# Delta stage of a fused two-layer block: triangular blocks of 16 instead of 32, and other engines and orders around them

**Trace summary.** The page is one execution under the profiler, slowest core; times in us unless marked ns, Lnnn a source line. Parts: engine busy times, 40 slices in busy tenths (PEclk is TensorE's granted clock), DMA queues, the critical chain, the costliest instruction groups (busy, mean ns, idle before and its releaser), DMA issues. The chain is left out here.

```text
span 700.2 us, 7606 instructions; the slowest of 8 cores (686.7 to 700.2 us)
## 1 busy us (share of the span) xinstructions
PE 503.9 (72%) x2794; PEld 375.3 (54%) x2794; DVE 374.7 (54%) x783; ACT 250.5 (36%) x402; POOL 232.6 (33%) x137
## 2 busy tenths in 40 slices
PE   7438846874749760772687358776679999999977
PEld 4213212353537640752575357675557888888862
DVE  1766662254655898788643833438255535443340
ACT  2515485610556540241221113130363545542022
POOL 2672818750078370070002000106085353100420
PEclk9756565595688995595788759998788999999999
DMA  4783000002401102600110010020153923000000
GB/s 106 217 174 124 0 1 0 2 0 31 140 0 33 24 21 46 200 3 0 23 31 1 0 16 1 1 82 1 50 179 96 323 68 74 20 0 1 1 1 30
DMA packets 37527, 37.20 MB, mean 53 GB/s; under 512 B 21943, under 2 KB 28514, under 8 KB 37490
## 3 DMA queue, kind: packets, MB, share of 16 engines
q1 hardware_dynamic: 37122, 36.14, 18.0%
q10 hardware_dynamic: 368, 0.59, 0.3%
HBM read 31.04 MB, written 5.24 MB: 52 GB/s over the span
## 5 line engine op out<-in xcount | busy, mean ns | idle before, releaser
L1181 POOL TENSOR_TENSOR ro<-osum,minus_half 128x8 f32<-128x8 f32 x4 | 7.5, 1882 | 188.3 <-DVE osum L1599 188.3
L674 DVE TENSOR_REDUCE maxima<-scores 128x2 f32<-128x1024 f32 x32 | 37.7, 1218 | 35.2 <-PE scores L726 35.2
L1540 DVE SCALAR_TENSOR_TENSOR ytmp<-yrow,mblk 128x2 f32<-128x2 f32 (+30 forms) x124 | 50.5, 407 | 4.4 <-DVE resid L1633 0.2
L615 ACT ACTIVATE probs<-scoresT 128x512 f32<-128x512 f32 x64 | 34.9, 595 | 46.3 <-PE scoresT L751 44.9
L751 PE MATMUL scoresT<-qstack,kstack 49*128 49x512 f32 x64 | 29.1, 687 | 29.5 <-ACT probs L615 19.7
L2238 DVE SCALAR_TENSOR_TENSOR pre<-m_ups,b,up 128x512 f32<-128x512 f32 (+1 forms) x27 | 20.1, 745 | 45.3 <-ACT up L2149 45.0
L751 PEld LDWEIGHTS scoresT<-qstack,kstack 49*128 49x128 f32 x64 | 12.7, 274 | 47.6 <-ACT probs L615 29.2
L2149 ACT ACTIVATE up<-m_ups,b 128x512 f32<-128x512 f32 (+1 forms) x27 | 18.5, 685 | 52.6 <-PE m_ups L2312 52.6
L1775 PE MATMUL g_tri<-T,room 32*32 32x32 f32 x128 | 4.3, 237 | 44.7 <-DVE T L1554 30.3
L1542 DVE TENSOR_REDUCE yrow<-ytmp 128x1 f32<-128x2 f32 (+30 forms) x124 | 31.9, 257 | 4.3
L1234 ACT ACTIVATE qkvg<-g_front 128x512 f32<-128x512 f32 x32 | 18.7, 596 | 40.7 <-DVE O L1607 20.7
(11 more groups left out here) (370 smaller groups left out, 1449.3 us busy)
## 6 DMA issues: line engine op xcount, KB each, us to landing
qkvg<-in_w SPq DMA_DIRECT2D x9, 704.0 KB, 7.5
w<-in_w2a SPq DMA_DIRECT2D x9, 256.0 KB
staged<-qk_hi SPq DMA_DIRECT2D x8, 256.0 KB, 5.4
mblk<-g_blocks SPq DMA_DIRECT2D x16, 128.0 KB, 2.7
room<-in_fwd SPq DMA_DIRECT2D x1, 2048.0 KB, 10.5
inv<-in_inv SPq DMA_DIRECT2D x1, 2048.0 KB, 15.5
staged<-qk_lo SPq DMA_DIRECT2D x4, 256.0 KB, 5.9
room<-in_Wk SPq DMA_DIRECT2D x1, 1024.0 KB, 13.2
```

The costliest lines, as they stand in the source:

```text
L615: act.activation(probs[:, n % RING, i, :], scoresT[:, i % 2, :], ACT.Exp, scale=0.25)\
L674: dve.tensor_reduce(maxima[:, t, 2 * p:2 * p + 2], scores[:, 2 * (u % 2):2 * (u % 2) + 2, :], AXX, ALU.max).then_inc(score_free, 1)
L1540: inv(dve, dve.scalar_tensor_tensor(out=ytmp[:, 0:r, 0:n], in0=yrow[:, 0:r, 0:n], scalar=-1.0, in1=column, op0=ALU.mult, op1=ALU.mult))
```

**Old kernel.**

| | before |
|---|---|
| time, median of 3 runs | 706.75 us (704.84 to 710.73) |
| span of the profiled execution, slowest core (core 3) | 700.2 us |
| spans of the 8 cores | 686.7 to 700.2 us |
| granted TensorE clock, mean of a core | 0.801 to 0.815 |
| PE busy | 503.9 us (72%) |
| DVE (VectorE) busy | 374.7 us (54%) |
| ACT (ScalarE) busy | 250.5 us (36%) |
| POOL (GpSimd) busy | 232.6 us (33%) |

**Task.**

```python
q = l2norm(silu(h @ Wq)); k = l2norm(silu(h @ Wk)); v = silu(h @ Wv)      # 8 heads of 128
beta = sigmoid(h @ Wb); alpha = exp(-exp(A_log) * softplus(h @ Wa + dt_bias))

def step(Sst, inp):
    q_t, k_t, v_t, a_t, b_t = inp
    Sst = Sst * a_t[..., None, None]
    kv = jnp.einsum('bhd,bhde->bhe', k_t, Sst)
    delta = (v_t - kv) * b_t[..., None]
    Sst = Sst + jnp.einsum('bhd,bhe->bhde', k_t, delta)
    o_t = jnp.einsum('bhd,bhde->bhe', q_t, Sst) * scale
    return (Sst, o_t)

o = rms_norm(o) * o_norm_w * silu(h @ Wg);  x = x + o.reshape(b, s, H * DV) @ Wo
x = x + square(relu(rms_norm(x) @ W_fc)) @ W_proj
```

**Patch.**

- The diagonal blocks inverted on VectorE are 16 wide instead of 32: 15 steps of two instructions, each row on its own partition, with the block's rows fetched broadcast to its 16 partitions; the inverted rows no longer go through memory. One level (16 to 32) is added on TensorE, with a copy on ScalarE and a subtraction, transposes and copies on VectorE.
- GpSimd keeps the roots, some clearing and the making of two constants. Decay inputs, scaling of keys and values and the two weight cuts go to VectorE; the decay mask becomes one more product, of a large negative triangle and the identity, added on TensorE ahead of the exponential; the output norm's weight becomes a scale of ScalarE's copy instead of a product over Wo.
- The store of the taps is issued in the delta stage, from a buffer of its own, and waited for ahead of the first fetch of blocks into that buffer.
- The orders on TensorE, ScalarE and VectorE are new.

```diff
-    def store(self, sp, taps):
-        sp.wait_ge(self.gathered, self.ROUNDS)
-        to = taps.rearrange("(a b) (i j g) -> j a b i g", b=LB, i=2, j=4)
...
+    def store(self, sp):
         for j in range(4):
             for i in range(2):
-                sp.dma_start(to[j, :, :, i, :], self.taps[LA * j:LA * (j + 1), :, i, :]).then_inc(self.stored, 16)
-        sp.wait_ge(self.stored, 8 * 16)
-
...
-            tables.store(sp, taps)
 
         @block.gpsimd
...
-            sp.dma_start(yinit[:, :, :], w["yinit"]).then_inc(masks_in, 16)
+            sp.dma_start(halves[:, :], w["halves"]).then_inc(masks_in, 16)
+            sp.dma_start(unit[:, :], w["unit"]).then_inc(masks_in, 16)
             sp.dma_start(onw[:, :], w["onw"].rearrange("o e -> e o")).then_inc(masks_in, 16)
+            tap_store.store(sp)
+
+            def store_blocks(t):
+                sp.wait_ge(mp_done, t + 1)
+                for b in range(B16):
+                    sp.dma_start(blocks[t, b, :, :, :], mps[t % KEPT][sixteen(b), :, 0, sixteen(b)])\
+                      .then_inc(blocks_out, 16)
 
             def fetch_blocks(t):
-                sp.wait_ge(mp_done, t + 1)
-                for b in range(4):
-                    sp.dma_start(blocks[t, :, b, :, :].rearrange("h j i -> j h i"),
-                                 mps[t % KEPT][diagonal(b), :, 0, diagonal(b)]).then_inc(blocks_out, 16)
-                sp.wait_ge(blocks_out, (t + 1) * 4 * 16)
-                if t >= 2:
-                    sp.wait_ge(rows_done, t - 1)
-                for par in range(4):
-                    sp.dma_start(mblk[diagonal(par), t % 2, :, :], blocks[t, :, :, :, :].rearrange("h b j i -> (h b) j i"))\
-                      .then_inc(blocks_in[t % 2], 16)
-
-            def place_rows(t):
-                sp.wait_ge(rows_done, t + 1)
-                across = rows[t, :, :, :, :].rearrange("h b (s q) i -> (h b) s q i", q=4)
-                for par in range(4):
-                    sp.dma_start(across[:, :, par, :], yrow[diagonal(par), :, :]).then_inc(rows_out, 16)
-                sp.wait_ge(rows_out, (t + 1) * 4 * 16)
+                sp.wait_ge(blocks_out, (t + 1) * B16 * 16)
                 if t == 0:
-                    sp.wait_ge(zeros_done, 1)
-                if t >= 2:
-                    for k in range(G):
-                        stb[k].wait_full(sp, ("W", t - 2, k))
-                for b in range(4):
-                    sp.dma_start(Y[diagonal(b), t % 2, :, diagonal(b)],
-                                 rows[t, :, b, :, :].rearrange("h r i -> r h i")).then_inc(rows_in, 16)
-
+                    tap_store.wait(sp)
+                else:
+                    sp.wait_ge(solved, t)
+                for b in range(B16):
+                    sp.dma_start(across[sixteen(b), :, :, :], blocks[t, b, :, :, :].partition_broadcast(N16))\
+                      .then_inc(blocks_in, 16)
+
+            store_blocks(0)
             fetch_blocks(0)
+            store_blocks(1)
             fetch_blocks(1)
-            place_rows(0)
-            fetch_blocks(2)
             for f in range(2):
                 fb[f].wait_full(sp, ("proj", Q_, last, f))
             for k, (to, name) in enumerate(((wo, "Wo"), (wfc, "Wfc"), (wproj, "Wproj"))):
                 sp.dma_start(to[:, :, :], w[name].rearrange("(c p) n -> p c n", p=P)).then_inc(late_in[k], 16)
-            place_rows(1)
-            place_rows(2)
-            fetch_blocks(3)
-            place_rows(3)
+            for t in range(2, NT):
+                store_blocks(t)
+                fetch_blocks(t)
             sp.wait_ge(r_done, last)
             for k in range(G):
...
             pool.wait_ge(ln_asked, 1)
             pool.tensor_tensor(rs[:, :, :], var[:, :, :], minus_half[:, 0:2, 0:NT], ALU.pow).then_inc(ln_done, 1)
-            cut_rest(pool, V_, 3)
-            decay_rates(0)
+            pool.memset(Y[:, :, :, :], 0.0)
+            pool.memset(T64[:, :, :], 0.0)
+            pool.memset(Z[:, :, :], 0.0).then_inc(zeros_done, 1)
+            pool.tensor_copy(eye4[:, :].rearrange("p (h e) -> p h e", h=HG),
+                             ident[:, :].unsqueeze(1).broadcast_to([P, HG, P])).then_inc(mask_done, 1)
+            pool.wait_ge(weights_in, IN)
+            pool.tensor_tensor(below_f[:, :], ident[:, :], upto[:, :], ALU.subtract).then_inc(mask_done, 1)
+            pool.wait_ge(mask_done, 2)
+            pool.tensor_scalar(below[:, :], below_f[:, :], 2.0 ** 14, None, ALU.mult).then_inc(mask_done, 1)
             pool.wait_ge(opb_done, 1)
+            key_root(0)
+            key_root(1)
             pool.tensor_tensor(root_b[:, :, :], opb[:, :, :], minus_half[:, :, :], ALU.pow).then_inc(root_b_done, 1)
-            pool.wait_ge(root_b_done, 1)
-            key_root(0)
-            pool.memset(Y[:, :, :, :], 0.0)
-            pool.memset(T64[:, :, :], 0.0).then_inc(zeros_done, 1)
-            key_root(1)
-            mask_decay(0)
-            decay_rates(1)
-            cut_rest(pool, G_, 4)
             key_root(2)
-            decayed_keys(0)
...
             key_root(3)
-            decayed_keys(1)
-            mask_decay(2)
-            decay_rates(3)
-            decayed_keys(2)
-            scaled_values(0)
             for t in range(NT):
                 output_root(t)
-                if t < last:
-                    scaled_values(t + 1)
-                if t == 0:
-                    mask_decay(3)
-                    decayed_keys(3)
-                    pool.wait_ge(late_in[0], 16)
-                    pool.wait_ge(masks_in, 2 * 16)
-                    pool.tensor_scalar(wo[:, :, :], wo[:, :, :], onw[:, 0:1], None, ALU.mult).then_inc(wo_scaled, 1)
...
+            def level_a16(t):
+                if t == 0:
+                    act.wait_ge(zeros_done, 1)
+                    act.wait_ge(masks_in, 3 * 16)
+                bank, h = of_tri(("a16", t))
+                h.wait_full(act, ("a16", t))
+                act.activation(Z[:, :, 0:N16], narrow(bank, N16), ACT.Copy, scale=halves[:, 1:2]).then_inc(h.free, 1)
+
             def level_a32(t):
+                act.wait_ge(turned, t + 1)
+                for p in range(2):
+                    act.activation(T64[diagonal(p), :, diagonal(p)], Tc[diagonal(p), :, :], ACT.Copy)
                 bank, h = of_tri(("a32", t))
                 h.wait_full(act, ("a32", t))
                 for p in (1, 3):
...
-                    act.activation(heads(ogT, k), split(front[:, k, :]), ACT.Copy).then_inc(fb[k].free, 1)
+                    act.activation(heads(ogT, k), split(front[:, k, :]), ACT.Copy, scale=onw[:, 0:1])\
+                       .then_inc(fb[k].free, 1)
 
...
             def decayed_products(t):
-                dve.wait_ge(E_done, t + 1)
+                for k in range(G):
+                    of_tri(("decay", t, k))[1].wait_emptied(dve, ("decay", t, k))
                 for i in range(4):
                     bank, h = of_tri(("mp", t, i))
...
-            def start_rows(t):
+            def solve(t):
+                if t == 0:
+                    dve.wait_ge(masks_in, 3 * 16)
+                inv(dve, dve.tensor_copy(Y16[:, :, :], unit[:, :].unsqueeze(1).broadcast_to([P, GH, N16])))
+                dve.wait_ge(blocks_in, (t + 1) * B16 * 16)
+                for n in range(N16 - 1):
+                    right = slice(n + 1, N16)
+                    shape = [P, GH, N16 - 1 - n]
+                    inv(dve, dve.tensor_tensor(step[:, :, right], across[:, n, :, right],
+                                               Y16[:, :, n:n + 1].broadcast_to(shape), ALU.mult))
+                    ins = dve.tensor_tensor(Y16[:, :, right], Y16[:, :, right], step[:, :, right], ALU.subtract)
+                    inv(dve, ins)
+                dve.sem_inc(solved, 1)
+
+            def spread_blocks(t):
                 if t > 0:
-                    dve.wait_ge(rows_out, t * 4 * 16)
-                else:
-                    dve.wait_ge(masks_in, 2 * 16)
-                dve.tensor_copy(yrow[:, :, :], yinit[:, :, :])
-                dve.wait_ge(blocks_in[t % 2], (t // 2 + 1) * 4 * 16)
-                inv(dve, dve.memset(mblk[:, t % 2, :, :].rearrange("p j i -> p (j i)")[:, 0:N32 * N32:N32 + 1], -1.0))
-
-            def solve_rows(t, first, end):
-
-                for i in range(first, end):
-                    n, r = i + 1, i // 4 + 1
-                    column = mblk[:, t % 2, 0:n, i].unsqueeze(1).broadcast_to([P, r, n])
-                    inv(dve, dve.scalar_tensor_tensor(out=ytmp[:, 0:r, 0:n], in0=yrow[:, 0:r, 0:n], scalar=-1.0,
-                                                      in1=column, op0=ALU.mult, op1=ALU.mult))
-                    ins = dve.tensor_reduce(yrow[:, 0:r, i], ytmp[:, 0:r, 0:n], AXX, ALU.add)
-                    inv(dve, ins)
-                if end == N32:
-                    dve.sem_inc(rows_done, 1)
-
-            def turn_blocks(t):
-                dve.wait_ge(rows_in, (t + 1) * 4 * 16)
```

(221 more changed lines are left out.)

90 lines of the change are left out of this document (36 added, 54 removed).

**Outcome.** Run time went down by 10.0%.

| | before | after |
|---|---|---|
| time, median | 709.67 us (704.84 to 710.73, 5 runs) | 636.91 us (633.48 to 639.59, 5 runs) |
| span of the profiled execution, slowest core | 700.2 us | 635.0 us |
| spans of the 8 cores | 686.7 to 700.2 us | 622.3 to 635.0 us |
| granted TensorE clock, mean of a core | 0.801 to 0.815 | 0.817 to 0.849 |
| PE, DVE, POOL busy | 503.9, 374.7, 232.6 us | 509.8, 325.6, 194.0 us |

The ratio of the times is 0.9002, with a 95% interval of 0.897 to 0.9034: some 70 us less.

The account below looks back on a forecast made before the run. The prediction took a chain through VectorE, for which TensorE waits 75.2 us, to bound the kernel. Its terms, 7 + 9 + 18 + 14 + 12 - 8 = 52 us of gain, led to 655 us, range 632 to 680.

Parts of the forecast that it names:

- The handover: Start of the delta stage, where 7.48 us pass while the taps are stored: 7 us given back.
- Early roots for the keys: TensorE's wait for scaled keys, whose roots wait behind GpSimd's weight cut: 9 of 11.7 us given back.
- The first inverse: TensorE's wait for the first tile's inverted blocks: about 18 us back, from shorter solve and no return trip, net of one more level.
- The second inverse and what lies between: TensorE's wait for the second tile's inverse, and the work between: about 14 us given back.
- The wait of the residues behind the last tile's row steps: TensorE's wait for residues that queue behind VectorE's row steps, 18.8 us: about 12 us given back.
- The added level: Extra joining level on TensorE and ScalarE: costs some 2 us a tile, 8 us in all.
- late broadcast fetches: Fetch 15 us late in all four tiles, 20 us moved onto VectorE's chain: about 727 us; slower by over 1%, chance 0.03.

**Why the prediction was right, and which terms it sized wrong.**

Below, a stretch is the time between two fixed marks in the traces, nearly all of them instructions of TensorE, as a median over the 8 cores. A run's distance from another is the difference of their ratios to the kernel before on the same chip, times 702 us: the changed kernel stands at 0.9002. The kernel before took 709.7 us on the chip of the main comparison and 701.9 to 702.2 us on those of the other runs, so bare times of different chips can lie nearer than the distance given.

The main cause of the gain is the length of VectorE's row steps in the inversion of the diagonal blocks. They took 91 us with 32-wide blocks and take 32.5 us with 16-wide ones, and TensorE and ScalarE wait for them in every tile. With 63 us of repeated products put into the new steps the kernel took 692.8 us, 60 us more than the changed kernel; with two thirds of the steps left out of the kernel before, it took 655.6 us against 701.9, 45 us less, with everything else as it was. The prediction named this chain, and the measured 636.9 us lie in its range of 632 to 680 us, near its lower end: it forecast 52 us of gain where about 70 came. Term by term:

- **The handover, forecast 7 us: right.** The stage starts 7.3 us earlier. With the store of the taps waited for there again the gap ahead of the stage was back at 7.33 us, the stage started 6.5 us later, and the kernel took 5 us longer (ratio 0.9075).
- **Early roots for the keys, forecast 9 of TensorE's 11.7 us of waiting for scaled keys: nearly right.** The stretch from the stage's start to the first turned keys (which wait for these roots) went from 37.8 to 29.9 us. With GpSimd's passes and weight cuts given back it took 41.0 us, and the kernel 17 us longer; 11 us of that are in this stretch and the rest lies further on, where the prediction had no term for GpSimd: 10.2 us on the way to the first deltas and 5.2 before the state of tile 2, less 8.5 in between. The reason given was incomplete: the prediction had the roots wait behind GpSimd's weight cut. On core 3 before, the cut ended at 200.91 us and the keys' norms were ready at 200.93; what stood between them and the first key root, at 208.24, were a decay input of 1.90 us and the roots that scale the values, of 5.44 us. The change gives the decay inputs to VectorE and puts those roots behind the first two key roots.
- **The first inverse, forecast 18 us: too small.** TensorE's wait ahead of the first level fell from 24.0 to 6.4 us, 17.6 us, about the size of the term. But the stretch from the first keys to the first deltas shrank by 23.3 us, although it bears most of the added level: the level's work done twice added 6.1 us here. Two thirds of the row steps left out of the kernel before gave 22.0 us in this stretch, and GpSimd's passes given back cost 10.2. Two things were left out of the forecast. In the kernel before, the turn of tile 0's blocks (279.12 us on core 3) stood on VectorE behind 19 row steps of tile 1, which the change takes away; what this alone gave was not run. And the joining chain of 9.5 us, during which TensorE had nothing else, now runs between the projections of values and gates and the work on tile 2's keys; this part is read from the order and the timelines and was not run alone.
- **The second inverse and what lies between, forecast 14 us: too large.** The stretch from the first deltas to the state of tile 1 gave 10.0 us, from 44.1 to 34.1. Row steps are not all of it: with two thirds of them left out of the kernel before it gave 4.5 us. Ahead of the turn of tile 1's blocks VectorE gates tile 0, beside GpSimd's passes in the kernel before. That took 11.1 us on five cores and 7.6 on the other three, where it takes 2.2 in the changed kernel; on the three cores this stretch was 42.6 to 42.8 us, on the five 43.9 to 44.7. Core 3 before:

```profile
start us, us, engine line op out<-in xcount [idle before <-releaser]
...
303.63 11.08 DVE L1607 SCALAR_TENSOR_TENSOR O<-O,ro,qkvg 128x128 f32<-128x128 f32 x8 [1.53 <-POOL ro L1181]
```

- **The wait of the residues behind the last tile's row steps, forecast 12 us: the largest miss.** TensorE's deltas of tile 2 waited 16.5 us for VectorE's residues, and the prediction took a part of it. The whole wait went: the stretch from the first product with the state of tile 2 to these deltas lost 15.9 us, from 21.1 to 5.2. The stretch behind it, to the state of tile 3, lost another 4.9 us. Some 2 us of these are a wait for tile 3's turned blocks that is gone (2.0 to 2.4 us on the 8 cores before); most of the rest is TensorE's clock, as two timelines of TensorE show, core 3 before:

```profile
start us, us, engine line op out<-in xcount [idle before <-releaser]
...
407.87 3.76 PE L1839 MATMUL g_state<-RU,Y 128*128 128x128 f32 x16 [16.49 <-DVEq L1568]
414.70 6.52 PE L1876 MATMUL g_front<-wo,ogT 128*128 128x256 f32 x16
```

  and core 0 after:

```profile
start us, us, engine line op out<-in xcount [idle before <-releaser]
...
338.40 2.05 PE L1896 MATMUL g_state<-RU,Y 128*128 128x128 f32 x16
341.10 3.69 PE L1933 MATMUL g_front<-wo,ogT 128*128 128x256 f32 x16
```

  The same products took 3.76 and 6.52 us behind the idle time and 2.05 and 3.69 us without it, 4.5 us less together; the added level's products, which now stand between them, take some of that back. Windows of ten us behind the deltas' start, before and then after, show the granted clock (the column PEclk), 0.50 or 1.2 GHz and 1.00 or 2.4 GHz:

```profile
core 3: us, PE busy (x) PEld busy (x) DVE busy (x) ACT busy (x) POOL busy (x), PEclk, DMA share, GB/s
...
407.90:417.90 10.00, 7.92 (x56) 6.94 (x57) 1.30 (x3) 1.94 (x4) 0.00 (x0) 0.50 0.11 18
```

```profile
core 0: us, PE busy (x) PEld busy (x) DVE busy (x) ACT busy (x) POOL busy (x), PEclk, DMA share, GB/s
...
338.40:348.40 10.00, 10.00 (x163) 9.24 (x156) 5.04 (x19) 5.15 (x16) 0.00 (x0) 1.00 0.02 4
```

  The Trainium skill, "TensorE: Matmul & The Clock Gate", in "What's actually happening", says that the array runs at 1.2 GHz when it has been idle. The trace agrees, with 0.50 granted behind 16.49 us of waiting.
- **A new wait, not forecast.** The row steps of tile 3 moved to a place ahead of the gating of tile 1 on VectorE. ScalarE can empty the bank that the down projection of the MLP reuses only when that gating is done, so the down projection waits: 11.3 us on TensorE. With these steps 16 us longer the kernel took 647.8 us, 16 us more (ratio 0.9228). This wait goes with the stretch from the state of tile 1 to that of tile 2, which gained 0.6 us only, where the kernel before with two thirds of its steps left out gained 8.6.
- **The added level, forecast 8 us of cost on the path: on the path, but too small.** With its products, one copy and one transpose done twice the kernel was 11 us slower (ratio 0.9153, from two runs), and the level has more work than that. The prediction also counted part of it twice: its 18 us for the first inverse were already net of one more level, and the 8 us for all four tiles were taken off as well.
- **The way to a slower kernel, late broadcast fetches: it did not happen.** The sixteen DMAs of a tile, eight out and eight back, take 5.1 to 5.6 us and 3.6 to 3.9 us to issue, and VectorE waited 1.4 us for blocks in all four tiles together.

What stays open: the saved second trip through memory, the mask as a product and the new orders were not taken out one by one. VectorE waited 9.6 us in all for the inverted rows to come back in the kernel before (core 3), and how much of that was on the path is not shown. The parts are not additive either: taking 60 us of row steps off VectorE in the old surroundings gave 45 us, and putting 63 us on in the new cost 60.

**What to carry to other kernels.**

Price a change by stretches between fixed events on the waiting engine, not by the longest single wait: the stretch holds the wait, the bare chain behind it and the slower clock after it. When serial steps of one engine feed another in every tile, shortening them can be worth most of their length: here three quarters of it in the old surroundings, nearly all in the new. A new place for the rest may only move the wait, as it did here in tile 3, when something behind that place feeds the critical engine. An added small level of joins is worth it when it takes out far more serial steps than it costs, here 59 us of VectorE for at least 11 us on the path.

**What the runs showed of the hardware.**

An idle TensorE is paid for twice: in the kernel before it waited 16.5 us, and two groups of products behind that took 4.5 us more, at a granted clock of 0.50 instead of 1.00.

GpSimd can block VectorE. In the kernel before, this step on 8 elements per partition, part of the keys' norms, took 4.35 us on VectorE (core 3), and it ended with GpSimd's weight cut beside it, 196.33 + 4.58 = 200.91 us against 196.58 + 4.35 = 200.93 us; the same step in the changed kernel takes 0.17 us.

```profile
start us, us, engine line op out<-in xcount [idle before <-releaser]
...
196.58 4.35 DVE L1499 SCALAR_TENSOR_TENSOR norm<-norm,opb 128x8 f32<-128x8 f32 x1
```

```profile
start us, us, engine line op out<-in xcount [idle before <-releaser]
196.33 4.58 POOL L1083 TENSOR_TENSOR vg_lo<-room,vg_hi 128x2048 fp32r<-128x2048 f32 x1 [18.30 <-ACT vg_hi L1229]
```

The gating took 847 ns a head before, as a mean over three tiles (1453, 544 and 544), 543 ns with GpSimd's passes given back (748, 339 and 542), and 346 ns after. The Trainium skill, "SBUF — State Buffer", says in "Who interferes with whom" that an instruction of VectorE with two inputs in SBUF contends with one of GpSimd that reads SBUF. In its "Summary: rules for kernel authors" the Trainium skill says that the second one to issue is blocked until the first finishes. The trace agrees: VectorE's step started 0.25 us behind GpSimd's cut, and the two ended within 0.02 us of each other. The prediction had no term for it. The same weight cut takes 4.6 us on GpSimd and 2.3 us on VectorE.
